# Cross-attention and mixture-of-experts kernel: queries prepared one turn further ahead, their low half by GpSimd, and parts of the routing stage moved between engines

## What was changed

Queries: normalisation (f1) and query (f2) run one turn further ahead (5 and 4 in place of 4 and 3), and a query written in one turn is read back at the start of the next. ScalarE writes a second, float32 scaled copy of the query (q32), and GpSimd subtracts the high half from it; before, VectorE made the low half from PSUM. Normalisation 1 is applied by ScalarE (scale and shift), normalisation 2 by VectorE; GpSimd keeps the powers and takes over small additions. The queue's order in a turn is: read query, store, write query, read maxima, weights, next x, write maxima. Ahead of the turns the keys are made, written and read by batch; the values are made in turn -2, and the projection weights are loaded in turn -1. Heads are taken in pairs, so that one score matmul covers two heads of 154 keys where a group allows, in groups of 3, 3, 2, 3, 3, 2. The output bias is one matmul of two rows in place of two. In the last two turns VectorE splits weights at the end.

```diff
-FIRST, LAST = -4, NT + 2
-GROUPS = [(0, 3), (3, 3), (6, 3), (9, 3), (12, 2), (14, 2)]
+FIRST, LAST = -3, NT + 2
+GROUPS = [(0, 3), (3, 3), (6, 2), (8, 3), (11, 3), (14, 2)]
...
-            return [i + n if 0 <= i + n < NT else None for n in (4, 3, 2, 0, -1, -2)]
+            return [i + n if 0 <= i + n < NT else None for n in (5, 4, 2, 0, -1, -2)]
...
+            write_k(0)
+            write_q(0)
+            read_k(0)
+            read_q(0)
+            write_k(1)
+            read_k(1)
 
             def turn(i):
                 f1, f2, sc, mt, b1, b2 = stages(i)
-                if 0 <= i + 1 < NT:
-                    read_m(i + 1)
+                if i > -3 and i + 3 < NT:
+                    read_q(i + 3)
+                if i == -1:
+                    read_m(0)
                 if b2 is not None:
                     store(b2)
-                if 4 <= i + 5 < NT:
-                    load_x(i + 5)
-                if f2 is not None and f2 > 0:
+                if f2 is not None:
                     write_q(f2)
-                    read_q(f2)
-                for u in weight_units(i + 1) if i > -3 else []:
+                if 0 <= i < NT - 1:
+                    read_m(i + 1)
+                for u in weight_units(i + 1):
                     load_w(u)
+                if i == -1:
+                    sp.dma_start(late[:], pack_o).then_inc(s.o_in, 16)
+                    sp.dma_start(c16[:], c16_in).then_inc(s.c16_in, 16)
+                    sp.dma_start(ids[:], ids_in).then_inc(s.c16_in, 16)
...
+                if -1 <= i < NT - 6:
+                    load_x(i + 6)
                 if sc is not None:
                     write_m(sc)
...
+            def query_lo(t):
+                pool.wait_ge(s.q_sc, t + 1)
+                if t >= 2:
+                    pool.wait_ge(S[f"qd_w{(t - 2) % 4}"], 48 * ((t - 2) // 4 + 1))
+                pool.tensor_tensor(q16[:, t % 2, 1, :], q32, q16[:, t % 2, 0, :], ALU.subtract).then_inc(s.q_lo, 1)
...
-                pool.tensor_scalar(xn, xr[:, t % 8, :], mv1[:, 0:1], rs1[:, 1:2], ALU.subtract, ALU.mult).then_inc(s.xn_d, 1)
...
-                pool.tensor_scalar(xn2[:], xr[:, t % 8, :], mv2[:, 0:1], rs2[:, 1:2], ALU.subtract, ALU.mult).then_inc(s.xn2_d, 1)
...
                     rows_lo(b2, b2 % 2)
+                if f2 is not None and f2 > 0:
+                    query_lo(f2)
+                if b2 is not None:
+                    least(b2)
                     chosen(b2)
                 if f1 is not None:
-                    normed1(f1)
+                    rstd1(f1)
                 if b2 is not None:
                     weights_of(b2, b2 % 2)
                 if b1 is not None:
-                    normed2(b1)
+                    rstd2(b1)
...
                 if mt is not None:
                     exps(mt, 3)
                     exps(mt, 4)
+                if f1 is not None:
+                    normed1(f1)
...
+            def normed1(t):
+                act.wait_ge(s.shift1, t + 1)
+                wait(act, s.xnT_ps, t)
+                nc.scalar.activation(xn, xr[:, t % 8, :], ACT.Identity, bias=rs1[:, 2:3], scale=rs1[:, 1:2]).then_inc(s.xn_d, 1)
...
                 nc.scalar.activation(q16[:, t % 2, 0, :], q_ps[:, D:2 * D], ACT.Copy, scale=SQ).then_inc(s.q_hi, 1)
+                wait(act, s.q_lo, t)
+                nc.scalar.activation(q32, q_ps[:, D:2 * D], ACT.Copy, scale=SQ).then_inc(s.q_sc, 1)
...
-                dve.scalar_tensor_tensor(out=q16[:, t % 2, 1, :], in0=q_ps[:, D:2 * D], scalar=SQ, in1=q16[:, t % 2, 0, :],
-                                         op0=ALU.mult, op1=ALU.subtract).then_inc(s.q_lo, 1)
+            def normed2(t):
...
+                dve.tensor_scalar(xn2[:], xr[:, t % 8, :], mv2[:, 0:1], rs2[:, 1:2], ALU.subtract, ALU.mult).then_inc(s.xn2_d, 1)
...
                 if sc is not None:
-                    for g in range(3):
-                        maxima(sc, g)
-                if f2 is not None and f2 > 0:
-                    query_lo(f2)
+                    maxima(sc, 0)
+                    maxima(sc, 1)
+                if b2 is not None:
+                    normed2(b2)
+                if sc is not None:
+                    maxima(sc, 2)
...
-                for u in units[0:1]:
+                for u in units[0:1] if i < NT else []:
                     split_w_lo(u)
...
+                for u in earlier[1:2] + units[0:1] if i >= NT else []:
+                    split_w_lo(u)
-                if i == -3:
+                if i == -2:
                     values()
                 if i == -1:
                     bo_split()
...
                 pe.wait_ge(s.xn_d, t + 1)
-                wait(pe, s.q_lo, t)
+                wait(pe, s.q_sc, t)
...
-                for j in range(n):
-                    hh, p = (first + j) // NP, (first + j) % NP
-                    dst = ps[:, seq % 3, j * KW:j * KW + NK]
-                    last = mm(dst, qs[:, slot, p, :], kk[:, b, p, hh * KW:hh * KW + NK], True, kink is None, True)
+                while at_ < end:
+                    p, hh = at_ // 2, at_ % 2
+                    both = hh == 0 and at_ + 1 < end
+                    width = KW + NK if both else NK
+                    dst = bank[:, (at_ - first) * KW:(at_ - first) * KW + width]
+                    last = mm(dst, qs[:, slot, p, :], kk[:, b, p, hh * KW:hh * KW + width], True, kink is None, True)
...
-                    for z in range(2):
-                        last = mm(misc[:, D:2 * D], c16[0:1, H_SMALL:H_SMALL + P], bo_hl[:, z, :], False, z == 1)
-                    last.then_inc(s.pr_ps, 1)
+                    mm(misc[:, D:2 * D], c16[0:2, H_SMALL:H_SMALL + P], bo_hl[:], False, True).then_inc(s.pr_ps, 1)
```

More of the change, by code:

```diff
@@ L51 @@
 C_LE = C_SLOPE + NK
-C_END = C_LE + E * E
+C_ROW = C_LE + E * E
+C_END = C_ROW + 1
 H_ID, H_TRI, H_ONE = 0, P, 2 * P
@@ L64 @@
 A_CTX, A_END = 770, 770 + DC * B * EXT
+A_ONE = A_CTX + DC * EXT
 V_W, V_B, V_CTX, V_END = 0, 512, 768, 768 + DC * B * P
@@ L78, in constants @@
     c[:, C_MINUS] = -1.0
+    c[1, C_ROW] = -1.0
     r = np.arange(P)
@@ L130, in by_key @@
     def by_key(keys):
-        return keys.reshape(B, -1, DC, P).transpose(3, 2, 0, 1).reshape(P, -1)
+        return keys.reshape(B, -1, DC, P).transpose(3, 0, 2, 1).reshape(P, -1)
     ext, last = np.zeros((B, EXT, D), np.float32), np.zeros((B, P, D), np.float32)
@@ L263, in program @@
         bk_s = early[:, A_END + V_END + 544:A_END + V_END + 546]
[L264 to L267, removed]
+        bo16 = early[0:2, A_END + V_END + 546:A_END + V_END + 546 + D // 2].bitcast(f16)
+        k32 = ptu_w[:, 0:616].rearrange("p (b h k) -> p b h k", b=B, h=2)
+        k16 = ptu_w[:, 616:1232].bitcast(f16).rearrange("p (b a h k) -> p b a h k", b=B, a=2, h=2)
+        kb32 = ptu_w[0:H, 1232:1540].rearrange("p (b k) -> p b k", b=B)
+        kb16 = ptu_w[0:H, 1540:1848].bitcast(f16).rearrange("p (b a k) -> p b a k", b=B, a=2)
         slope = ptu_w[0:H, 1848:1848 + NK]
@@ L275, in program @@
         xT_ps = [ps[:, 6, :].bitcast(f16)[:, 0:512], ps[:, 7, :].bitcast(f16)[:, 0:512]]
-        S = {n: sem(n) for n in """c_in c16_in a_in wq_in v_in o_in bqk_in kink_in q_init z_kk z_vv z_vt z_pad z_nb z_cum padid list_init
-            fold_d wkb_d bks_d k_ps kb_ps k32_d k_hi k_lo kb_d kb_hi kb_lo kd_w kk_in0 kk_in1 v_ps vt_d v_done
+        S = {n: sem(n) for n in """c_in c16_in a_in0 a_in1 wq_in v_in o_in bqk_in kink_in q_init z_kk z_vv z_vt z_pad z_nb z_cum padid list_init
+            fold_d wkb_d bks_d k_ps kb_ps k32_d k_hi k_lo kb_d kb_hi kb_lo kd_w0 kd_w1 kk_init kk_in0 kk_in1 v_ps vt_d v_done
             x_in0 x_in1 x_in2 x_in3 x_in4 x_in5 x_in6 x_in7 x2_out
-            w_stage0 w_stage1 w_stage2 w_stage3 w_hi w_lo0 w_lo1 w_lo2 w_lo3 bo_hi bo_lo
-            st1_d mv1_d ve1_d rstd1 xn_d xnT_ps xnT_d q_ps q_hi q_lo qd_w0 qd_w1 qd_w2 qd_w3 q_in0 q_in1 q_in2 q_in3
+            w_stage0 w_stage1 w_stage2 w_stage3 w_hi w_lo0 w_lo1 w_lo2 w_lo3 bo_up bo_hi bo_lo
+            st1_d mv1_d ve1_d rstd1 shift1 xn_d xnT_ps xnT_d q_ps q_hi q_sc q_lo qd_w0 qd_w1 qd_w2 qd_w3 q_in0 q_in1 q_in2 q_in3
             s_ps mx_d nb_d nbT_d md_w0 md_w1 m_in0 m_in1 m_in2 m_in3 st_ps p_done pv_d oe_d otr_ps rec_d o_norm oT_ps oT_d pr_ps x2_d
@@ L310, in weight_units @@
         def weight_units(i):
[L312 to L318, removed]
+            count = lambda j: 1 if j in (-1, 7) else 2 if 0 <= j < 15 or j == 16 else 0
+            first = sum(count(j) for j in range(-1, i))
+            return list(range(first, first + count(i)))
         def unit_place(u, lo):
@@ L415, in read_m @@
                 sp.dma_start(qs[R_MAX:R_MAX + 65:64, t % 4, :, :].rearrange("p n (j t) -> p n j t", j=4), src).then_inc(S[f"m_in{t % 4}"], 16)
+            sp.dma_start(a_sb[:, 0:A_ONE], pack_a[:, 0:A_ONE]).then_inc(s.a_in0, 16)
             load_x(0)
-            sp.dma_start(a_sb, pack_a).then_inc(s.a_in, 16)
```

(166 more changed lines are left out.)

39 lines of the change are left out of this document (15 added, 24 removed).

## The program it belongs to

```python
x = x + attention(layernorm(x), ctx)      # x: 2 x 1024 x 256, ctx: 2 x 154 x 256, 16 heads of 16,
                                          # a linear position bias on the scores, projection Wo, bo
def ffn(x):                               # on layernorm(x), added to x
    g = softmax(x @ Wg + bg)              # 8 experts
    top_scores, top_idx = top_k(g, 2)
    top_scores = top_scores / (sum(top_scores) + 1e-8)
    for e in range(8):
        h = gelu(x @ W1[e] + b1[e])       # 256 -> 1024
        y = h @ W2[e] + b2[e]             # 1024 -> 256
        out += y * weight_of(e)           # 0 for tokens that did not choose e
    return out
```

## Where the time went without the edit

| | |
|---|---|
| median of three runs | 510.2 us (507.28 to 512.9) |
| profiled execution, own time | 508.91 us |
| its span | 507.1 us |
| mean granted TensorE clock (share of full) | 0.922 |
| PE busy / weight loads | 419.6 us (83%) / 330.3 us (65%) |
| DVE / ACT / POOL busy | 312.6 us (62%) / 232.4 us (46%) / 223.7 us (44%) |
| first scores start | 24.34 us |
| first transposes of the expert stage on PE | 256.37 us |

### Its profile

How to read it: one execution, slowest core, us unless ns; L and a number is a source line. 1 busy time by engine, 2 the same in 40 slices (tenths; PEclk the granted TensorE clock), 3 DMA queues, 4 the chain that set the end, 5 groups by cost and what they waited for, 6 DMA issues and landing times. The chain is left out here.

```text
span 507.1 us, 16158 instructions
## 1 busy us (share of the span) xinstructions
PE 419.6 (83%) x5137; PEld 330.3 (65%) x5138; DVE 312.6 (62%) x875; ACT 232.4 (46%) x607; POOL 223.7 (44%) x305
## 2 busy tenths in 40 slices
PE   5565768897888999995179899989989998999981
PEld 2554556676666778873168677668867876777760
DVE  5357848796778777554526466636664765566560
ACT  1333636564555564563234444534543553445430
POOL 3123528887888886677602222222222232122232
PEclk9865979898989999998579999989998999999997
DMA  6574455555646535333322223113222322122110
GB/s 225 134 229 150 139 152 189 175 175 192 215 136 185 165 123 163 122 123 127 127 64 37 39 41 53 35 29 45 46 44 31 53 38 43 34 43 47 22 12 0
DMA packets 52967, 50.70 MB, mean 100 GB/s; under 512 B 22672, under 2 KB 47024, under 8 KB 52784
## 3 DMA queue, kind: packets, MB, share of 16 engines
q1 hardware_dynamic: 45192, 41.07, 27.0%
q0 software_dynamic: 7152, 8.47, 9.9%
q10 hardware_dynamic: 576, 0.53, 0.3%
HBM read 33.73 MB, written 17.50 MB: 101 GB/s over the span
## 5 line engine op out<-in xcount | busy, mean ns | idle before, releaser
L976 PE MATMUL ps<-area,wts 128*128 128x128 f16 (+1 forms) x2896 | 197.0, 243 | 0.1
L976 PEld LDWEIGHTS ps<-area,wts 128*128 (+1 forms) x2896 | 157.5, 103 | 41.0 <-issue 2.1
L976 PE MATMUL ps<-wts,area 128*128 x624 | 153.4, 330 | 2.2 <-DVE area L934 1.8
L718 ACT ACTIVATE area<-ps,late 128x128 f32<-128x128 f32 x312 | 89.2, 368 | 115.0 <-PE ps L976 115.0
L932 DVE TENSOR_SCALAR area<-area 128x512 f16<-128x512 f32 x78 | 33.0, 424 | 77.8 <-ACT area L718 77.7
L976 PE MATMUL ps<-area 128*128 128x154 f16 (+2 forms) x928 | 71.0, 236 | 12.0 <-DMA area<-qd 11.1
L976 PEld LDWEIGHTS ps<-area 128*128 128x128 f16 (+1 forms) x928 | 59.8, 107 | 21.2 <-issue 8.1
L595 POOL DMA_INDIRECT out<-o,row_id x20 | 31.6, 1579 | 95.1 <-issue 65.0
L595 POOL DMA_INDIRECT out<-xn,row_id x19 | 30.0, 1579 | 92.4 <-issue 79.8
L804 DVE TENSOR_REDUCE mx<-ps 128x3 f32<-128x462 f32 (+1 forms) x96 | 53.1, 579 | 24.3 <-PE ps L976 23.9
L621 ACT ACTIVATE area<-ps 128x512 f32<-128x512 f32 x80 | 47.3, 595 | 27.7 <-PE ps L976 25.5
(11 more groups left out here) (121 smaller groups left out, 419.1 us busy)
## 6 DMA issues: line engine op xcount, KB each, us to landing
stage<-in_w SPq DMA_DIRECT2D x32, 512.0 KB, 5.0
area<-xlist SPq DMA_DIRECT2D x39, 130.0 KB, 2.0
area<-qd SPq DMA_DIRECT2D x16, 256.0 KB, 2.7
qd<-wts SPq DMA_DIRECT2D x48, 64.0 KB, 1.9
area<-in_x SPq DMA_DIRECT2D x16, 128.0 KB, 2.3
out<-area SPq DMA_DIRECT2D x16, 128.0 KB, 1.8
xlist<-pad_rows SPq DMA_DIRECT2D x11, 130.0 KB, 2.5
area<-in_b SPq DMA_DIRECT2D x1, 1024.0 KB, 5.0
```

The lines of the kernel that those rows point to most:

```text
L718: last = nc.scalar.activation(h32[par][:, c * P:(c + 1) * P], h_ps[par][m][:, f * P:(f + 1) * P], ACT.Gelu_apprx_tanh, bias=b1T[:, ds(e * ...
L976: return nc.tensor.matmul(out_, lhsT, rhs, start=start, stop=stop, skip_group_check=skip)
```

## Timing with the edit

Faster: a run takes 3.5% less time than it did.

The changed kernel takes 492.06 us (489.28 to 494.25, four runs) against 509.07 us for the kernel before in the same comparison: a ratio of 0.9653, 95% interval 0.9576 to 0.973. It is faster, by about 17 us. The profiled execution's span went from 507.1 to 487.3 us; the profiled execution after is the fastest of its four (489.28 us), so the traces differ by 19.8 us, somewhat more than the medians.

A forecast was written before the change was run, and what follows sets the result against it. The prediction took TensorE, held by waits on other engines and transfers, to pace the 245 us routing stage, with the expert stage unchanged. Gains of 10 + 13 + 2 + 2 less 4 gave 23 us, so 487 us, range 475 to 501.

The forecast's parts named there:

- The second normalisation, 10 us forecast: Routing turns: moved from GpSimd to VectorE, it ends about 0.8 us of TensorE's wait per turn, about 10 of 13.6 us.
- The first normalisation and the queries a turn earlier, 13 us forecast: Routing stage: normalisation on ScalarE and earlier query fetch give a turn of slack, saving 13 of 22.4 us of waits.
- The ramp, 0 forecast: Before the turns: keys split by batch start scores some 4 us earlier; the value projection moved there takes that back.
- The later load of the projection weights, 4 us of loss forecast: Ramp: VectorE now waits for the projection weights, which are loaded later; 4 us set against the gains.
- The shorter last turns, 2 us forecast: Last turns of the routing stage: they become shorter, worth 2 us.
- The fewer, wider score matmuls: Score matmuls on TensorE in the routing stage: fewer and wider ones are worth perhaps 2 us.

## Review

### Why the prediction's sum held and some of its steps did not

The forecast was 487 us, 23 us less; measured were 492.06 us, 17 us less.

**The main cause.** The time came down by 17 us because two things that held TensorE in the turns of the routing stage were both removed: queries that came back late from memory, and a second normalisation that GpSimd applied too slowly. With the query parts undone together (the lead: a query is made one tile earlier and read back a turn later; the queue's order: the query is read ahead of the maxima; the low half by GpSimd), and all else as changed, the kernel took 504.04 us; with the second normalisation alone back on GpSimd it took 501.55 us; the changed kernel takes 492.06 us. They hold in turn, whichever comes last, so their prices do not add up. The 15 turns between the first and the last projection show it:

| 15 turns, us | second normalisation on GpSimd | on VectorE |
|---|---|---|
| queries by the old route | 176.59 (kernel before) | 177.82 |
| queries by the new route | 171.29 | 162.89 |

In the runs with VectorE, the old route is the one with lead, order and low half undone. On the new route the faster normalisation brings 8.4 us. On the old one the turns are 1.2 us longer than before: the waits changed places, from 11.1 us for the second normalisation and 5.8 us for queries before to 3.3 and 10.8 us. This cell is not a clean pair, as the kernel before differs in more (the first normalisation on GpSimd, narrower score matmuls); with the first normalisation put back on GpSimd too, the turns took 176.88 us. Of the other 6.1 us of the traces, 4.0 lie in the ramp and the rest behind the turns.

**The second normalisation, 10 us forecast: the size held.** The step read the wait for GpSimd's 1.23 us and set VectorE's 0.42 us against it. The instruction took 0.41 us there, and with it put back the kernel was slower by 8.8 us by the ratios (0.9826 against 0.9653). Against the kernel before, the wait fell by 6.4 us, from 13.6 to 7.2. The step did not see that the move pays only when the queries are on time.

**The first normalisation and the queries a turn earlier, 13 us forecast: near in sum, wrong in its parts.** The wait for queries fell from 11.1 us to none, but the one for the first normalisation only from 11.3 to 9.6 us, nearly all of it in the ramp. Of the 22.4 us of waits that the step drew on, only 6.6 lay in the turns of the kernel before, so its nearness is in part luck. The prediction gave the credit to the slack of a turn. With that lead alone undone the kernel took 490.81 us, no slower, and with the queue order alone undone, the maxima read first again, 493.11 us: either is enough. Undone together, and with the low half, they cost 11.4 us by the ratios (0.9876 against 0.9653), because the old order puts the query's write behind the read of maxima that are themselves behind two weight transfers of 512 KB each: the queue stood 60.3 us for the written maxima, and queries kept TensorE waiting 10.8 us in the turns. Putting the first normalisation back on GpSimd as well moved the time from 504.04 to 505.07 us, less than the runs can tell apart. Whether the low half has a share in that joint effect was not tried; undone by itself it made no difference (491.21 us).

**The clock was left out of the sum.** At and behind stands of TensorE it ran at half its clock in the turns before, 17.0 us in all: 10.2 us behind two stands for queries (3.64 and 2.19 us), 6.8 us behind two for the second normalisation (1.66 and 1.52 us). In the turns after it never did. With the query parts undone it did again for 17.1 us, at stands for queries. At most half of that time, 8.5 us, is lost, on top of the waits. How much of it reaches the time stays open: with the first normalisation put back on GpSimd as well, the turns had only 6.8 us at half clock, and were shorter by no more than 0.9 us (176.88 against 177.82). That the gain did not come out above the forecast is due to the next point.

**What was given back.** TensorE now waits 7.6 us, 11 times, for the logits; that wait was 0.3 us before. The forecast took every microsecond of a removed wait as one off the time. With the lead undone, 5.6 us of waits for queries came back, 7.1 us left three other waits, and the time stayed. That the sum came within 5 us is thus in part luck: the clock and the ramp, which it did not count, and the waits that came in place of others worked against each other.

**The ramp, 0 forecast: missed.** The step let the value projection take back the 4 us that the keys by batch would bring. The scores start 2.4 us earlier and the first projection 4.0 us earlier: by the timelines the values are projected without a pause from 25.50 to 30.86 us, where TensorE had stood 3.93 us for the first normalisation, and the stand of 4.73 us for queries ahead of the first scores is gone, with one of 3.41 us for the first normalisation in its place. No run isolates the parts of the ramp; in the traces with one part of the change undone the first projection came between 52.2 and 54.3 us, so the 4.0 us are uncertain by about 2.

**The later load of the projection weights, 4 us of loss forecast: over-sized.** VectorE does wait for it, 5.1 us, and TensorE waits once for maxima that VectorE takes behind it, by the timeline of TensorE after:

```profile
44.59 1.81 PE L1022 MATMUL ps<-area 128*128 128x314 f16 x12 [2.87 <-DVE mx L849]
```

That is 2.9 us, inside a ramp that is shorter all the same. **The shorter last turns, 2 us forecast,** came to 0.5 us (12.69 to 12.20). The fewer, wider score matmuls, put at 2 us, were not isolated; with them in place but queries by the old route the turns were no shorter than before (177.82 against 176.59 us).

### What to carry to other kernels

Before one credits one of several waits in a turn, one asks which of them would be last if it were gone: here each of two removals was worth 8 to 12 us on top of the other, and the faster normalisation, as far as these runs show it, nothing without the other. An in-order queue that waits at its head for something just written at its tail delays all behind it; moving that read back, or giving what stands behind it a turn of slack, cured it here, and one of the two was enough. A wait of TensorE can cost more than its own length, by the slower clock behind it; the granted clock of the stretch gives an upper bound.

### What was not expected of the hardware

The same 128x256 scale and subtract, one tensor in and one out, takes 1.23 us at best and 2.08 us in the median on GpSimd for the first normalisation before, and 0.41 us on VectorE for the second; the first on ScalarE took 0.60 us in the median after. The small work of GpSimd varies as well: its 128x8 addition that makes `sel` took 189 to 1112 ns after.

The new wait for the logits has a part that the trace does not explain. In the timeline of all engines after:

```profile
137.21 0.41 PE L1022 MATMUL ps<-area 128*64 128x128 f16 x8
137.56 0.61 PE L1022 MATMUL ps<-late,x2T 128*128 128x8 f32 x4
...
138.82 1.08 ACT L645 ACTIVATE area<-ps 128x512 f32<-128x512 f32 x2 [1.26 <-PE ps L1022]
138.88 0.17 DVE L874 SCALAR_TENSOR_TENSOR lg<-ps,late 128x8 f32<-128x8 f32 x1 [0.84 <-PE ps L1022]
139.19 0.41 PE L1186 MATMUL ps<-c,o 128*128 128x128 f32 x2 [0.78 <-DVE lg L874]
```

ScalarE and VectorE take up these results 1.20 and 0.71 us after the recorded ends of the matmuls; in the kernel before it was about 0.04 us. The Trainium skill, "Perfetto Trace Analysis", Tensor Engine Instruction, says that the ends of TensorE's instructions are computed and not observed, so TensorE may really have been behind its record. Whether it was, or what else held it, stays open.
